# An MLP whose rectifier runs ahead of the weight splitting, with loads in another order and its first up products inside the last attention step

### What does this kernel compute?

```python
x = x + tanh(g_xattn[0]) * xattn0(layernorm(x), ctx, ctx, Wq, Wk, Wv, Wo)   # 16 heads, 64 keys
x = x + tanh(g_ffn[0]) * ffn0(layernorm(x), ...)
x = x + tanh(g_xattn[1]) * xattn1(layernorm(x), ctx, ...)
x = x + tanh(g_ffn[1]) * ffn1(layernorm(x), ...)
# in ffn1 each head takes cap = 4 // 16 = 0 rows, so it is layernorm(x) * ln_g + ln_b

def ffn0(x, ...):            # D = 512, HIDDEN = 2048
    top1 = argmax(softmax(x @ gate_w.T))
    masked = x[None] * one_hot(top1).T[:, :, None]
    h = relu(einsum('end,edh->enh', masked, w1) + b1)
    routed = (einsum('enh,ehd->end', h, w2) + b2).sum(0)
    shared = relu(x @ sw1 + sb1) @ sw2 + sb2
    return routed + shared
```

### Which lines change?

- In the turn of each piece ScalarE rectifies first and then splits a later piece.
- `first_loads` loads four shared pieces instead of two, in the last step but one of attention; later shared pieces use two of the four ring slots.
- In that step ScalarE and GpSimd split pieces 0 and 1; at the start of the last step TensorE makes up products 0 and 1, and VectorE makes their low halves ahead of the residuals of that step's first two output blocks.
- At the first routed tile two pieces are loaded before the wait for the scattered lists, and four more (up to piece 11) ahead of the store of the last shared tile; the lists of each routed tile are loaded after piece 15 instead of 12.
- The gate scores of the next shared tile are made at pieces 12 to 14 instead of 12 to 15.

```diff
...
                 if s.has_v:
                     normalise(s.u + 1, 1 - s.par, i)
+                if s.beyond and i < 2:
+                    mlp.first_split_lo(pool, i)
...
             last_norm_scale(NT - 1)
-    def scalar(act):
+    def scalar(act, mlp=None):
         def weights_hi(m, w):
...
                 for i in exponents[kind, a] if s.has_v else ():
                     exponent(s.u + 1, 1 - s.par, i)
+                if s.beyond and kind == OUT and a < 2:
+                    mlp.first_split_hi(act, a)
                 for i in last_norms[kind, a] if final and s.has_last else ():
...
                 for i in shifts[kind, a] if s.has_v else ():
                     softmax_shift(s.u + 1, v_par, s.pair + s.par, i)
+                if mlp and not s.has_v and kind == OUT and a < 2:
+                    mlp.first_hidden_lo(dve, a)
                 if kind == OUT:
...
         def step(s):
+            if mlp and not s.has_v:
+                for j in range(2):
+                    mlp.first_up(pe, j, score_free, SUB * s.u + SUB - 1, free, XT_READY)
             produced = placed(PRODUCED, s.plan)
...
     ALL_SCATTERED = 16 * (LIST // P)
     AHEAD, FAR_AHEAD, RING = 3, 8, 4
-    LISTS_AFTER = 12
+    LISTS_AFTER, EARLY = 15, 2
     PLACED, PLANNED = 10, 20
...
         return order[bass.ds(start * HALF, groups(t) * P), :].rearrange("(p g) o -> p (g o)", p=P)
+    def slot(j, routed):
+
+        return j % RING if routed or j < RING else j % 2
+
     def first_loads(sp):
         for e in range(2):
             sp.dma_start(gate_rows[:, e, :], gate_w[e:e + 1, :].to_broadcast([P, D])).then_inc(gate_w_in, 16)
-        for j in range(2):
+        for j in range(RING):
             sp.dma_start(stage[:, j, 0:WCOL], w_all[0][j]).then_inc(shared_in[j], 16)
...
             e = tile_expert(NT)
             rows = list_rows(tile_start(NT), NT)
+            for j in range(2):
+                sp.dma_start(stage[:, j, 0:WCOL], w_all[e + 1][j]).then_inc(routed_in[j], 16)
             sp.wait_ge(scattered, 16 * GROUPS)
             sp.dma_start(x_list[:, :], rows).then_inc(x_list_in, 16)
             sp.wait_ge(fall_terms, 4 * NT)
-            for j in range(RING):
+            for j in range(2, RING):
                 sp.dma_start(stage[:, j, 0:WCOL], w_all[e + 1][j]).then_inc(routed_in[j], 16)
...
                 sp.wait_ge(fall_row, b + 1)
                 sp.dma_start(fallback[b], fall_sum[:, b, :]).then_inc(rows_out, 16)
-            for j in range(RING, FAR_AHEAD):
+            for j in range(RING, FAR_AHEAD + RING):
                 sp.wait_ge(w_ready, chunk(NT, j - RING, True))
...
             if not routed:
                 if is_at(s, 0):
-                    for j in range(2, CH):
-                        sp.wait_ge(w_ready, j - 1)
-                        sp.dma_start(stage[:, j % 2, 0:WCOL], w_all[0][j]).then_inc(shared_in[j % 2], 16)
-                        if j == 4:
+                    for j in range(RING, CH):
+                        sp.wait_ge(w_ready, j - 3 if j < RING + 2 else j - 1)
+                        sp.dma_start(stage[:, slot(j, False), 0:WCOL], w_all[0][j]).then_inc(
+                            shared_in[slot(j, False)], 16)
+                        if j == 6:
                             shared_loads(0)
-                        if j == 7:
+                        if j == 8:
                             next_x(0)
...
             if more:
                 next_rows = list_rows(tile_start(s + 1), s + 1)
-            for j in range(FAR_AHEAD if is_at(s, NT) else 0, CH):
+            for j in range(FAR_AHEAD + RING if is_at(s, NT) else 0, CH):
                 sp.wait_ge(w_ready, chunk(s, j - RING, True))
...
         tiles_loop(sp, body)
+    def split_lo(pool, s, j, routed):
+        ring = slot(j, routed)
+        pool.wait_ge(w_split, chunk(s, j, routed))
+        pool.tensor_tensor(b1[:, j:j + 1], stage[:, ring, 2 * D:WCOL], zero[:, 0:1], ALU.add)
+        pool.tensor_tensor(w_hl[j][:, 1], stage[:, ring, 0:2 * D], w_hl[j][:, 0].bitcast(F32),
+                           ALU.subtract).then_inc(w_ready, 1)
+
+    def split_hi(act, j, ring):
+        act.activation(w_hl[j][:, 0], stage[:, ring, 0:2 * D], ACT.Copy).then_inc(w_split, 1)
+
+    def hidden_lo(dve, s, j, n):
+        dve.wait_ge(hid_hi, CH * s + j + 1)
+        dve.tensor_tensor(h_hl[:, j % 2, 1, 0:n], hid_bank[j % 2][:, 0:n],
+                          h_hl[:, j % 2, 0, 0:n].bitcast(F32), ALU.subtract).then_inc(hid_ready, 1)
+
+    def up_products(pe, j, n):
+        for k in range(KC):
+            mm = product3(pe, hid_bank[j % 2][:, 0:n], [w_hl[j][:, h, k * P:(k + 1) * P] for h in range(2)],
+                          [xt[:, h, k, 0:n] for h in range(2)], k == 0, k == KC - 1)
+        mm.then_inc(hid_full, 1)
+
+    def first_split_hi(act, j):
+        act.wait_ge(shared_in[j], 16)
+        split_hi(act, j, j)
+
+    def first_split_lo(pool, j):
+        split_lo(pool, 0, j, False)
+
+    def first_hidden_lo(dve, j):
+        hidden_lo(dve, 0, j, TILE)
+
+    def first_up(pe, j, score_free, scores_read, xt_free, xt_ready):
+        pe.wait_ge(w_ready, j + 1)
+        if j == 0:
+            pe.wait_ge(score_free, scores_read)
+            pe.wait_ge(xt_free, xt_ready)
+        up_products(pe, j, TILE)
+
     def gpsimd(pool, clear_pairs):
...
         pool.affine_select(out=upto[:, :], in_=upto[:, :], compare_op=ALU.is_ge, fill=0.0,
                            base=0, pattern=[[1, P]], channel_multiplier=-1).then_inc(order_made, 1)
-        for j in range(AHEAD):
+        for j in range(EARLY, AHEAD):
             split(0, j, False)
...
                 act.wait_ge(piece_done, CH * (s - 1) + j + 1)
             else:
-                ring = j % 2
-                act.wait_ge(shared_in[ring], 16 * (j // 2 + 1))
+                ring = slot(j, False)
+                act.wait_ge(shared_in[ring], 16 if j < RING else 16 * ((j - RING) // 2 + 2))
                 if j == 11:
...
                 if j == 13:
                     act.wait_ge(a0.stored, a0.ALL_STORED)
-            act.activation(w_hl[j][:, 0], stage[:, ring, 0:2 * D], ACT.Copy).then_inc(w_split, 1)
-
-        for j in range(AHEAD):
+            split_hi(act, j, ring)
+
+        for j in range(EARLY, AHEAD):
             split(0, j, False)
...
             to_routed = routed or is_at(s, NT - 1)
             for j in range(CH):
-                if is_at(s, 0) and j + AHEAD < CH:
-                    split(s, j + AHEAD, False)
-                if routed and j + FAR_AHEAD < CH:
-                    split(s, j + FAR_AHEAD, True)
-                if to_routed and more and j + FAR_AHEAD >= CH:
-                    split(s + 1, j + FAR_AHEAD - CH, True)
                 if more and j == (13 if is_at(s, NT - 1) else 11):
...
                     last = act.activation(dst, hid_bank[j % 2][:, 0:n], ACT.Relu, bias=b1[:, j:j + 1])
                 last.then_inc(hid_hi, 1)
+                if is_at(s, 0) and j + AHEAD < CH:
+                    split(s, j + AHEAD, False)
+                if routed and j + FAR_AHEAD < CH:
+                    split(s, j + FAR_AHEAD, True)
+                if to_routed and more and j + FAR_AHEAD >= CH:
+                    split(s + 1, j + FAR_AHEAD - CH, True)
             if more:
...
         dve.wait_ge(order_made, 7)
+        SCORED_AT = {12: (0,), 13: (1,), 14: (2, 3)}
+
         def body(s, routed):
...
                 if more and j == (12 if is_at(s, NT - 1) else 10):
                     norm_shift(s + 1)
-                dve.wait_ge(hid_hi, CH * s + j + 1)
-                dve.tensor_tensor(h_hl[:, j % 2, 1, 0:n], hid_bank[j % 2][:, 0:n],
-                                  h_hl[:, j % 2, 0, 0:n].bitcast(F32), ALU.subtract).then_inc(hid_ready, 1)
+                if not (is_at(s, 0) and j < EARLY):
+                    hidden_lo(dve, s, j, n)
                 if is_at(s, 0) and j < SUB:
                     gate_scores(0, j)
-                if not to_routed and j >= CH - SUB:
-                    gate_scores(s + 1, j - (CH - SUB))
+                for i in SCORED_AT.get(j, ()) if not to_routed else ():
+                    gate_scores(s + 1, i)
                 if not routed and j in (4, 5, 6, 7):
...
                 pe.wait_ge(hid_ready, CH * s + j - 1)
             if j == 0:
-                if is_at(s, 0):
-                    pe.wait_ge(a0.free, a0.XT_READY)
-                else:
-                    pe.wait_ge(turn_free, KC * s)
-            for k in range(KC):
-                mm = product3(pe, hid_bank[j % 2][:, 0:n], [w_hl[j][:, h, k * P:(k + 1) * P] for h in range(2)],
-                              [xt[:, h, k, 0:n] for h in range(2)], k == 0, k == KC - 1)
-            mm.then_inc(hid_full, 1)
+                pe.wait_ge(turn_free, KC * s)
+            up_products(pe, j, n)
...
         def body(s, routed):
             more = not is_at(s, LAST)
-            up(s, 0, routed)
+            if not is_at(s, 0):
```

(28 more changed lines are left out.)

### What did one profiled run look like?

How to read it: one execution, slowest core, us unless ns; L and a number is a source line. 1 busy time by engine, 2 the same in 40 slices (tenths; PEclk the granted TensorE clock), 3 DMA queues, 4 the chain that set the end, 5 groups by cost and what they waited for, 6 DMA issues and landing times.

```text
span 2321.6 us, 28885 instructions
## 1 busy us (share of the span) xinstructions
PE 2155.3 (93%) x10308; PEld 1799.6 (78%) x10308; DVE 1033.2 (45%) x1695; ACT 904.5 (39%) x1341; POOL 899.4 (39%) x761
## 2 busy tenths in 40 slices
PE   4899998999999999997899999999999985799995
PEld 3788886788888888885688888888888874678884
DVE  4788885433332332331222222222222125899985
ACT  3444443423232232232344444444444433355452
POOL 1222222500000000006465675675665651377676
PEclk8899999999999999998999999999999997899998
DMA  7122331420220210202343443443442432112212
GB/s 258 60 82 78 100 122 55 164 73 1 72 72 0 72 68 5 72 35 68 107 142 108 141 158 104 145 151 98 151 157 85 156 114 91 55 60 85 92 41 73
DMA packets 112707, 218.74 MB, mean 94 GB/s; under 512 B 36456, under 2 KB 36985, under 8 KB 112380
## 3 DMA queue, kind: packets, MB, share of 16 engines
q1 hardware_dynamic: 103452, 191.03, 25.3%
q0 software_dynamic: 9184, 26.76, 3.4%
HBM read 177.88 MB, written 39.88 MB: 94 GB/s over the span
## 4 chain that ended last, share of the span: by engine, by line
PE 80%; DVE 8%; POOL 3%; issue 3%; DMA 3%; ACT 2%; SPq 0%; DVEq 0%; ACTq 0%; POOLq 0%
PE bank L118 15%; PE bank L120 15%; PE bank L119 15%; PE pair L120 10%; PE pair L119 10%; PE pair L118 10%; PE bank L836 1%; POOL order L1090 1%; DMA ml_stage<-w_all 1%; PE pair L1347 1%; PE bank L784 1%; DVE a_prob_t L687 1%; DVE a_top L664 1%; DVE a_mass L671 1%; DVE a_stats L641 1%
## 5 line engine op out<-in xcount | busy, mean ns | idle before, releaser
L1306 DVE TENSOR_TENSOR ml_h<-pair,ml_h 128x512 fp32r<-128x512 f32 (+1 forms) x272 | 183.9, 676 | 1085.9 <-ACT pair L1188 1082.7
L1188 ACT ACTIVATE ml_h<-pair,ml_b 128x512 fp32r<-128x512 f32 (+1 forms) x272 | 184.1, 677 | 839.3 <-PE pair L120 835.1
L118 PE MATMUL bank<-ml_w,ml_h 128*128 128x512 f32 x1056 | 418.4, 396 | 34.0 <-DVE ml_h L1306 34.0
L118 PE MATMUL pair<-xt,ml_w 128*128 128x512 f32 (+1 forms) x1088 | 416.9, 383 | 0.0
L119 PE MATMUL pair<-xt,ml_w 128*128 128x512 f32 (+1 forms) x1088 | 416.8, 383 | 0.0
L120 PE MATMUL pair<-xt,ml_w 128*128 128x512 f32 (+1 forms) x1088 | 416.8, 383 | 0.0
L119 PE MATMUL bank<-ml_w,ml_h 128*128 128x512 f32 x1056 | 414.5, 393 | 0.0
L120 PE MATMUL bank<-ml_w,ml_h 128*128 128x512 f32 x1056 | 414.1, 392 | 0.0
L1083 POOL TENSOR_TENSOR ml_w<-ml_stage,ml_w 128x1024 fp32r<-128x1024 f32 x160 | 385.0, 2407 | 0.0
L118 PEld LDWEIGHTS bank<-ml_w,ml_h 128*128 128x128 f32 x1056 | 200.1, 190 | 77.2 <-DVE ml_h L1306 36.3
L118 PEld LDWEIGHTS pair<-xt,ml_w 128*128 128x128 f32 x1088 | 205.1, 189 | 40.9
(11 more groups left out here) (171 smaller groups left out, 3356.8 us busy)
## 6 DMA issues: line engine op xcount, KB each, us to landing
ml_stage<-w_all SPq DMA_DIRECT2D x160, 512.5 KB, 3.7
x_tiles<-x SPq DMA_DIRECT2D x24, 1024.0 KB, 5.7
a_res<-x SPq DMA_DIRECT2D x16, 1024.0 KB, 7.6
ml_other<-w_all SPq DMA_DIRECT2D x32, 256.5 KB, 5.9
ml_res<-x SPq DMA_DIRECT2D x8, 1024.0 KB, 5.7
x1s<-ml_res SPq DMA_DIRECT2D x8, 1024.0 KB, 4.3
x<-a_res SPq DMA_DIRECT2D x7, 1024.0 KB, 4.4
out<-a_res SPq DMA_DIRECT2D x7, 1024.0 KB, 4.5
```

What stands on the lines that cost most here:

```text
L118: pe.matmul(out, w[0], x[1], start=start, stop=False)
L1188: last = act.activation(dst, hid_bank[j % 2][:, 0:n], ACT.Relu, bias=b1[:, j:j + 1])
L1306: dve.tensor_tensor(h_hl[:, j % 2, 1, 0:n], hid_bank[j % 2][:, 0:n], h_hl[:, j % 2, 0, 0:n].bitcast(F32), ALU.subtract).then_inc(hid_ready, 1)
```

### What were the times without the change?

| | before |
|---|---|
| time, median of 3 | 2324.08 us |
| profiled execution, its own time | 2323.55 us |
| its span | 2321.6 us |
| TensorE busy | 2155.3 us (93%) |
| VectorE, ScalarE, GpSimd busy | 1033.2, 904.5, 899.4 us |
| share of PE in the chain that ended last | 80% |
| DMA moved | 218.74 MB |

### What was expected?

TensorE, busy 93% of the span, was taken to bound the kernel, so only its holes and slow-clock stretches could be won. Sum: 2324.1 - 11 - 23 = 2290 us, range 2281 to 2303.

### Did it help?

The kernel now needs 2.2% less time.

| | before | after |
|---|---|---|
| time, median (lowest to highest), 4 runs each | 2323.85 us (2323.3 to 2324.91) | 2271.89 us (2271.18 to 2272.72) |
| ratio, 95% interval | | 0.9776 [0.9759, 0.9793] |
| profiled execution, its own time | 2323.55 us | 2272.26 us |
| its span | 2321.6 us | 2270.3 us |

The kernel is 52 us faster; 34 us were forecast, with 2281 to 2303 us as the range.

The account below looks back on a forecast made before the run.

Parts of the forecast that it names:

- The change acts on two places: Whole kernel: gains only at the handover from attention to the MLP, 11 us, and at the last shared tile, 23 us.
- about 11 us in all: Handover from attention to MLP: 5.3 us leave the MLP's front, a 4.23 us hole closes, a microsecond for the clock.
- whose cost was feared: Last attention step: GpSimd's added splits might delay it by more than the moved products win; part of the 2330 us case.
- The second term: MLP's front: four pieces loaded early and rectify ahead of split close TensorE's 4.23 us hole, with a microsecond for the clock.
- 23 us forecast: Last shared tile and the hole in 1140 to 1180: 28 us with the microsecond at 1100, less 5 us.
- 5 us for the gathered rows that stay in the way: Last shared tile: taken off because their normalisation still precedes the low half of piece 11 and the gather isn't earlier.
- the next hole: In 1140 to 1180, from loads behind the store: 5.85 us, won by issuing those loads ahead.
- Three more rectifies go ahead of the blocked split: Last shared tile: with two loads not waiting for the scatter, this gives TensorE over 16 us more to do.

### Why was the prediction too cautious, step by step?

The prediction had 11 us at the handover from attention to the MLP and 23 us at the change from shared to routed weights, 34 us in all. Measured were 52 us (2323.85 to 2271.89), and in the two profiled executions 51.3 us.

**The main cause of the gain.** Holes of TensorE, stretches in which it idles in a wait, closed in four places. Instructions were moved, out from behind others that held up their in-order queue or into a hole, and no engine became faster. The tiles are told apart here by when VectorE starts each tile's residuals. By these marks the gain is 21.5 us in the last shared and the first routed tile (210.44 to 188.97 us), 13.45 us at the handover, 9.0 us in the last half tile, and 7.8 us by the gate scores in the first seven shared tiles. The routed tiles gave 2.1 us back. The last 1.7 us lie outside the MLP and within the scatter of the runs. TensorE's waits for low halves of the hidden layer fell from 34.0 to 4.2 us in all.

**The step that failed: "The change acts on two places".** It acts on four. The prediction gave nothing to two small edits: the loads of the token lists moved from behind piece 12 to behind piece 15, and the gate scores moved from pieces 12 to 15 to pieces 12 to 14. Added alone to the kernel before, they took it from 2323.09 to 2304.43 us: 9.1 us in the last half tile, 7.75 us (6.44 and 1.31) in the first seven shared tiles. Their 16.85 us are nearly all of the 18.1 us between 2290 and 2271.89. With the lists alone put back in the kernel after, it took 2280.68 us against 2271.89, 8.8 us more, and the half tile went from 46.97 to 56.75 us.
- The lists: SyncE issues in program order, and ahead of the list stands a wait for the scatter of the tile before. In the whole tiles TensorE had no wait from it; in the half tile a piece takes half the time, and three weight loads waited until 1883.9 us. The page "DMA: Bandwidth & Descriptors" of the Trainium skill, section "Anatomy of one DMA — SWDGE (gpsimd) path", says that a semaphore wait happens on the issuing sequencer ahead of dispatch; by that, a wait holds all transfers behind it in that program, and the trace agrees: none was issued between 1868 and 1882.8 us.
- The gate scores: before, TensorE waited 4.8 us in seven waits for the low half of the turned x, a row of the totals that the prediction did not use. A hole of 0.69 us in each shared tile, worth 1.07 us there, comes seven times.

**The handover, "about 11 us in all": mechanism right, size low.** It had two terms. The first was moving two up products from the MLP's front into the hole of 5.32 us in the last attention step; it was given 5.3 us. With these products alone put back behind attention the kernel took 2277.86 us, and by its marks the move is worth 6.3 us: 5.44 us in shared tile 0, and 0.85 us in the attention tail, where TensorE without the hole kept a granted clock of 1.00 (366 to 377 us) and with it had 0.69, and 0.84 in the kernel before. The two splits on GpSimd and ScalarE inside attention, whose cost was feared, cost nothing that the marks show: the last normalisation followed 1.96 us of idle time on GpSimd. The second term was the hole in shared tile 0. It was given 4.23 us of idle time and one of clock; with the first term that is 10.5, called 11. It was 7.25 us (94.74 us with only the lists and gate scores moved, 87.49 us with all but the moved products): 4.0 us of idle time, and 3.2 us that the matmuls behind it lost at the lower clock. The wait closed by loading earlier, splitting two pieces early and rectifying ahead of the split together; which of these does it was not separated.

**The last shared tile and the start of the routed ones: 23 us forecast, 21.5 measured, from terms that missed in both directions.** The forecast gave this tile 17 us (16.8 us of idle time, 5 us of slow clock behind it, less 5 us for the gathered rows that stay in the way) and 5.85 us to the next hole, which lies in the first routed tile. The marks have 13.3 and 8.2 us. The slow clock was priced wrong at both: behind each hole twelve matmuls started about 0.43 us apart instead of 0.23, which is 2.4 us. The first hole had been given 5 us for it and the second nothing. What the first hole gave is 16.8 and 2.4 us less what is left there, a wait of 4.2 us and 1.7 us of slow matmuls (5.9 us, where 5 were taken off): 13.3 us. What the second gave is 5.86 us of idle time and 2.4 us. The rows of the kernel before at the first hole:

```profile
1100.93 0.79 PE L118 MATMUL bank<-ml_w,ml_h 128*128 128x512 f32 x1 [16.76 <-DVE ml_h L1306]
...
1103.23 0.63 PE L120 MATMUL bank<-ml_w,ml_h 128*128 128x512 f32 x1
1103.65 0.63 PE L118 MATMUL bank<-ml_w,ml_h 128*128 128x512 f32 x1
...
1106.30 0.39 PE L119 MATMUL pair<-xt,ml_w 128*128 128x512 f32 x1
1106.53 0.39 PE L120 MATMUL pair<-xt,ml_w 128*128 128x512 f32 x1
```

The wait of 16.8 us became one of 4.2 us, at the piece and for the reason that was named: VectorE takes the gathered rows ahead of the low half of piece 11. That the sum came out near is in part luck.

**"Three more rectifies go ahead of the blocked split": the credit for the order was wrong.** The two remedies overlap. With the routed splits put back ahead of the rectify and the early loads kept, the last shared tile took 99.43 us against 99.83 with both. With the first two loads put back and the rectify kept ahead it took 101.86 us, and TensorE's wait was one of 6.5 us for the load. With neither (the kernel before with only the lists and gate scores moved) it took 111.53 us. So either alone brings most of the gain, and beside the early loads the order adds nothing. It was the same in the first routed tile: 89.81 us with the four later loads put back, 88.83 us with the order put back, 97.05 us with neither. No run put both back in the kernel after; the kernel with neither lacks the changes at the handover too.

**A cost that was missed.** In routed code the rectify ahead of the split also puts a copy of 1.06 us ahead of that of the turned x at the tile's end. With the order put back the eight routed tiles took 2.4 us less. The time of that kernel (2270.44 us, 2268.77 to 2276.76) can't be told from that of the kernel after; its marks can.

**The clock.** "TensorE: Matmul & The Clock Gate" of the Trainium skill, section "What's actually happening", has two levels, 1.2 and 2.4 GHz; the granted clock of 0.50 in the idle window at 1090 to 1100 us of the kernel before, and of 1.00 from 1110 us on, agrees. TensorE's busy time fell by 10.3 of the 51.3 us with the same number of matmuls, while the mean granted clock rose from 0.970 to 0.978.

### What carries over to other kernels?

Price every hunk of a change at every place where it runs, each of many equal tiles and the odd last one too: two small edits brought a third of this gain. A wait in the queue that issues the loads delays all that stands behind it, so put transfers that feed the bound engine ahead of one that waits for another stage, and look first at the tile that is shorter than the rest. Where two remedies cover one hole, undoing each alone shows little for either; compare with a kernel that has neither before calling one useless. And price a hole with the slow matmuls behind it: here twelve of them cost 2.4 us each time.

### What was not expected of the hardware?

A hole costs more than its idle time: where TensorE idled 4.0 us in shared tile 0, closing it brought 7.25 us, and filling a hole of 5.32 us in the last attention step with two up products, 5.44 us of work, made the stretch around it 0.85 us shorter, not longer.

The same code in the last shared tile, where rows are scattered and gathered, took 97.3 to 99.8 us from one kernel to the next, with TensorE's wait for the gathered rows between 1.7 and 4.2 us. Six plain shared tiles together agree within 0.02 us. A difference of 2 us in the last one can't be read from one trace.
